# Earlier value copies, later FFN weights, ternary pieces and low parts on POOL, and a reordered last step, in a one-layer transformer

## Chip, core and metric

The kernel runs on one core of a Trainium2 chip. The metric is device time in microseconds (us). The engines are PE (TensorE matmul, with PEld for its weight loads), DVE (VectorE), ACT (ScalarE), POOL (GpSimd) and SP (SyncE, which here only issues DMAs).

## The reference

A batch of 16 x 256 token ids goes through a token table (256 wide), an attention block and a feed-forward block, both with a layernorm in front and a residual around them. Attention mixes the 16 positions of each batch entry (16 heads of 16). The feed-forward weights are reduced to -1, 0 and 1.

```python
h = jnp.moveaxis(jnp.take(W, x, axis=1), 0, -1) + b          # (16, 256, 256)
n = layernorm(h)
q, k, v = split(n @ in_proj_weight.T + in_proj_bias)         # 16 heads of 16
h = h + (softmax(q @ k.T * 0.25) @ v) @ out_proj_weight.T + out_proj_bias
n = layernorm(h)
def ternary(w):
    scale = jnp.maximum(jnp.mean(jnp.abs(w)), 1e-08)
    return jnp.clip(jnp.round(w / scale), -1.0, 1.0)
h = h + gelu(n @ ternary(W1).T + b1) @ ternary(W2).T + b2    # W1: 1024x256, W2: 256x1024
```

## The kernel before

**Tiling.** The 4096 tokens are cut into 16 chunks of 256 tokens (two tiles of 128). Attention works chunk by chunk. The feed-forward block works on blocks of two chunks (512 tokens): block m holds chunks 2m and 2m+1. fp32 operands of the large products are split into a high and a low f16 part, which ACT (high) and DVE (low, the difference) write.

**Steps.** Each engine has an order of its own, written out by hand, and semaphores tie the orders together. After a start for chunk 0, a step s does: scores, softmax and context of chunk s; queries, keys and values of chunk s+1; the first layernorm of chunk s+3; and from step 3 on, in odd steps, the up projection of block (s-3)/2 with its gelu, and in even steps the down projection of block (s-4)/2. Odd steps end with `scores` of an even step, even ones with `scores` of an odd one. Behind step 15 stands a tail: the down part of block 6, the up part of block 7, its down part.

**Names.** `values_placed(c)` on SP copies the values of chunk c (`v_sb`, written by ACT at line 808) in four DMAs to the block-diagonal `v_x` that `contexts(c)` on PE reads; it sits in SP's queue among the prefills of `hid` rows, the loads of w1 and w2 (1 MB each) and the DMA transposes `n1_turned` and `n2_turned` (line 242 and 253). `high_part1/2` (ACT, lines 766 and 772) and `low_part1/2` (DVE, lines 418 and 450) write the two parts of a chunk's normalised rows; both must be there before SP turns them. `normalise1/2` (DVE, lines 405 and 444) need `rstd` from POOL (`deviation1/2`, lines 311 to 323). POOL also issues the table gathers (`gather`, line 303) and two accumulating DMAs a chunk.

**Ternary weights.** ACT takes magnitudes of w1 and w2 into `sizes`, which lies in the memory of `act`, and signs into `t12`; `ternary(j)` (DVE, line 497) turns one of 8 pieces of 512 columns into -1, 0 or 1 with one instruction: pieces 0 to 3 are w1's, 4 to 7 w2's. The first four stand at the end of step 2, the others in step 3. `parts(m, f)` (DVE, lines 563 and 567) splits gelu's output for the down projection, `finish` (line 576) adds the residual into `y`, and `idle(n)` issues n matmuls on `ones` that nothing reads.

## Time and profile before

| | |
|---|---|
| median of 3 runs | 318.19 us (317.12 to 318.95) |
| the profiled execution: its own time | 319.27 us |
| the profiled execution: span | 317.5 us |
| busy in the span: PE, DVE, ACT, POOL | 274.8, 254.8, 213.1, 119.2 us |
| instructions | 9534 |

The profiled execution is one run, 1.08 us above the median; 1.77 us of its time lie outside the span. Busy time says how loaded an engine is on average; since the steps have different limits, what an edit is worth is read from the stretch in which it lies, by the idle time in front of an instruction and what ended it (the square brackets in the timelines below).

### The profile page before, as it was taken

The page shows a single profiled execution, that of the slowest core. Times are in us where ns is not written, and L with a number is a line of the kernel's source. Part 1 is how long each engine was busy: PE and PEld are TensorE (multiplying, and loading weights), DVE is VectorE, ACT ScalarE, POOL GpSimd, SP SyncE. Part 2 cuts the span into 40 slices and gives each one's busy share as a digit, 9 for nine tenths or more (in the row PEclk, how much of TensorE's full clock was granted, in tenths as well). Part 3 has the DMA queues.
Part 4 walks back from the last instruction along what each step waited for, and adds up shares of the span by engine and source line. Part 5 has one row for each costly group of instructions (what it writes and reads, how often), then busy time and mean ns, then how long its engine had stood idle before and what let it go on. Part 6 is the DMA issues. An engine that isn't in the chain of part 4 may idle for free.

```text
span 317.5 us, 9534 instructions
## 1 busy us (share of the span) xinstructions
PE 274.8 (87%) x3910; PEld 209.1 (66%) x3910; DVE 254.8 (80%) x504; ACT 213.1 (67%) x364; POOL 119.2 (38%) x133
## 2 busy tenths in 40 slices
PE   8979497883986899989998999899989999586796
PEld 8967386773455685778577857785778578334555
DVE  2876297979399978999899989998998798839473
ACT  5442529985594829894989498949894988345080
POOL 2868054895523526262626262222221111111100
PEclk9997699999699799999999999999999999889999
DMA  7559454999652867959785976657555513322602
GB/s 250 113 134 329 103 114 69 143 161 199 129 85 53 149 86 172 133 95 142 172 131 95 143 160 96 118 72 166 68 102 75 133 36 70 92 42 35 125 7 68
DMA packets 53258, 37.03 MB, mean 117 GB/s; under 512 B 33632, under 2 KB 46176, under 8 KB 52960
## 3 DMA queue, kind: packets, MB, share of 16 engines
q1 hardware_dynamic: 43136, 22.97, 34.4%
q0 software_dynamic: 9216, 12.59, 27.5%
q10 hardware_dynamic: 864, 0.88, 0.8%
q8 instruction: 31, 0.51, 0.7%
q14 instruction: 11, 0.09, 0.1%
HBM read 16.23 MB, written 4.19 MB: 64 GB/s over the span
## 4 chain that ended last, share of the span: by engine, by line
PE 29%; DVE 24%; issue 10%; ACT 7%; DMA 1%; SPq 0%; ACTq 0%; DVEq 0%
PE ps L932 29%; DVE row_max L456 4%; DVE w L563 3%; ACT act L828 2%; DVE prob_t L466 2%; DVE w L567 2%; DVE shifted L460 2%; ACT L828 2%; DVE n L444 1%; DVE stats L430 1%; DVE hid L424 1%; ACT k_x L799 1%; DVE n_parts L450 1%; DVE n L405 1%; DVE n_parts L418 1%
## 5 line engine op out<-in xcount | busy, mean ns | idle before, releaser
L932 PE MATMUL ps<-n_t,t 128*128 128x512 f16 x256 | 62.2, 394 | 12.4 <-DMA n_t<-n_parts 7.8
L932 PE MATMUL ps<-t,w 128*128 128x256 bf16 x512 | 61.2, 277 | 2.7 <-DVE w L567 2.7
L799 ACT ACTIVATE k_x<-ps,cols_sb,k_down 128x256 f32<-128x256 f32 x124 | 59.8, 569 | 2.3 <-PE ps L932 2.3
L303 POOL DMA_INDIRECT hid<-in_table,idx_sb x32 | 52.6, 1644 | 13.9 <-issue 8.5
L932 PEld LDWEIGHTS ps<-t,w 128*128 128x128 f16 x512 | 50.3, 99 | 10.7 <-DVE w L567 3.2
L932 PEld LDWEIGHTS ps<-n_t,t 128*128 128x128 bf16 x256 | 24.8, 101 | 41.6 <-DMA n_t<-n_parts 8.4
L828 ACT ACTIVATE act<-ps,cols_sb 128x512 f32<-128x512 f32 x64 | 41.2, 701 | 12.3 <-PE ps L932 11.9
L567 DVE TENSOR_TENSOR w<-act,w 128x512 f16<-128x512 f32 x64 | 42.7, 682 | 2.6 <-ACT w L836 1.5
L932 PE MATMUL ps<-n_t,w_hi 128*128 128x256 f16 x256 | 38.5, 273 | 1.7 <-DVE hid L424 1.4
L335 POOL DMA_DIRECT2D hid<-in_rows x16 | 16.3, 1022 | 57.6 <-DVE n L444 57.6
L319 POOL TENSOR_SCALAR var<-mom 128x2 f32<-128x2 f32 x16 | 5.8, 362 | 84.8 <-DVE mom L436 84.8
L785 ACT ACTIVATE q_t<-ps,cols_sb,w_down 128x256 f32<-128x256 f32 x32 | 16.4, 568 | 26.7 <-PE ps L932 26.7
L932 PE MATMUL ps<-v_x,prob_t 128*32 128x68 f32 x1024 | 20.3, 235 | 13.8 <-DVE prob_t L466 9.6
L778 ACT ACTIVATE prob<-shifted 128x1024 f32<-128x1024 f32 x16 | 16.9, 1057 | 21.3 <-DVE shifted L460 20.7
L932 PEld LDWEIGHTS ps<-v_x,prob_t 128*32 128x32 f32 x1024 | 17.8, 116 | 19.3 <-issue 14.8
L932 PEld LDWEIGHTS ps<-n_t,w_hi 128*128 128x128 f16 x256 | 24.1, 98 | 6.8 <-issue 3.7
L932 PE MATMUL ps<-ones 128*128 128x128 f32 x174 | 24.1, 298 | 1.0 <-DVE ones L597 1.0
L932 PE MATMUL ps<-n_t,w_lo 128*128 128x256 f16 x128 | 24.4, 273 | 0.0
L932 PEld LDWEIGHTS ps<-ones 128*128 128x128 f32 x174 | 23.2, 214 | 1.2 <-DVE ones L597 1.0
L330 POOL DMA_DIRECT2D hid<-bo_all x16 | 22.9, 1453 | 0.0
L456 DVE TENSOR_REDUCE row_max<-ps 128x32 f32<-128x1024 f32 x16 | 19.5, 1218 | 4.2 <-PE ps L932 4.2
L932 PE MATMUL ps<-w_hi,n_t 128*128 128x256 f16 x128 | 21.0, 291 | 1.8 <-ACT q_t L785 1.8
(86 smaller groups left out, 483.3 us busy)
## 6 DMA issues: line engine op xcount, KB each, us to landing
v_x<-v_sb SPq DMA_DIRECT2D x64, 68.0 KB, 3.3
hid<-in_rows SPq DMA_DIRECT2D x16, 256.0 KB, 4.6
hid<-bo_all POOLq DMA_DIRECT2D x16, 256.0 KB, 5.8
hid<-in_rows POOLq DMA_DIRECT2D x16, 256.0 KB, 4.5
out<-y SPq DMA_DIRECT2D x14, 256.0 KB, 2.3
w<-in_w SPq DMA_DIRECT2D x2, 1024.0 KB, 7.4
n_t<-n_parts SPq DMA_TRANSPOSE x56, 3.3
hid<-in_table,idx_sb POOLq DMA_INDIRECT x32, 5.1
```

Of the source, the lines that this page charges most:

```text
L303: nc.gpsimd.indirect_dma_start(hid[:, tile(c, t)], None, table, bass.IndirectOffsetOnAxis(ap=idx_sb[:, c * T + t:c * T + t + 1], axis=0), ...
L330: nc.gpsimd.dma_start(hid[:, chunk(c)], bo_all[:], accum_op=ALU.add).then_inc(bo_added[c % 4], 16)
L335: nc.gpsimd.dma_start(hid[:, chunk(c)], rows[:, ROW_B2, :], accum_op=ALU.add)\
L456: nc.vector.tensor_reduce(row_max[:], by_head, X, ALU.max).then_inc(max_done, 1)
L460: nc.vector.tensor_tensor(shifted[:].rearrange("p r (h k) -> p r h k", k=32), by_head, row_max[:].unsqueeze(3).to_broadcast([P, HALVES, SW ...
L563: nc.vector.tensor_copy(act_hi[:, f, :], act[:, f, :]).then_inc(hi_cast, 1)
L567: nc.vector.tensor_tensor(act_lo[:, f, :], act[:, f, :], act_hi[:, f, :], ALU.subtract)\
L778: nc.scalar.activation(prob[:], shifted[:], ACT.Exp, scale=SCALE).then_inc(exp_done, 1)
L785: last = nc.scalar.activation(q_t[:, c % 2, g, :], ps[:, BANK_Q, g * CT:(g + 1) * CT], ACT.Identity, bias=cols_sb[:, COL_BQ + g:COL_BQ + g ...
L799: last = nc.scalar.activation(k_x[:, c % 2, g, h, :], ps[:, BANK_K, g * CT:(g + 1) * CT], ACT.Identity, bias=cols_sb[:, col:col + 1], scal ...
L828: nc.scalar.activation(act[:, f, :], ps[:, up_bank(m, f), :], ACT.Gelu, bias=cols_sb[:, COL_B1 + f:COL_B1 + f + 1]).then_inc(gelu_done, 1)
L932: return nc.tensor.matmul(o, l, r, start=start, stop=stop)
```

## The change

It moves instructions on all five queues and changes no arithmetic.

- Start: PE makes the values of chunk 0 right behind its queries, ACT copies them in front of the high part of chunk 1, and SP places them in front of prefill 4, w1, prefill 5, w2 and a prefill 6 that before stood later. In steps 0 to 2 `idle(3)` ahead of `turn_first` is gone and the `idle(3)` behind it is `idle(4)`.
- Ternary weights: w2's four pieces go to POOL, with two instructions a piece, ahead of `deviation2(2)`; `low_part2(1)` goes ahead of the limits and w1's pieces.
- `low_part1(c)` for chunks 6 to 15 goes from DVE to POOL, between `deviation2(s)` and `deviation1(s+4)`; those of chunks 4 and 5 stay on DVE.
- In odd steps 5 to 13 ACT makes the context's high part before the rows' high part, and DVE's `low_part2` goes behind `parts(m, 0)`. `low_context` moves a few places in steps 0 and 1.
- Step 15 and tail: `finish` of block 5 goes ahead of `softmax_top(15)`; gelus 2 and 3 ahead of the context's high part; `normalise2(15)` and `low_part2(15)` go in between the last `parts` of block 6.

```diff
@@ sync
-            sp.wait_ge(gathered[2], 16 * T)
-            sp.dma_start(w12[:, 0, :], w1).then_inc(wff_landed[0], 16)
-            prefill(4)
-            prefill(5)
-            sp.dma_start(w12[:, 1, :], w2).then_inc(wff_landed[1], 16)
...
-            for s in range(-1, NC):
+            sp.wait_ge(gathered[2], 16 * T)
+            values_placed(0)
+            prefill(4)
+            sp.dma_start(w12[:, 0, :], w1).then_inc(wff_landed[0], 16)
+            prefill(5)
+            sp.dma_start(w12[:, 1, :], w2).then_inc(wff_landed[1], 16)
+            prefill(6)
+            for s in range(NC):
@@ gpsimd
+            def low_part1(c):
+                pool.wait_ge(n1hi_ready, c - BY_PE + 1)
+                nc.gpsimd.tensor_tensor(n1_parts[:, c % 2, :, 1, :], n1[:], n1_parts[:, c % 2, :, 0, :], ALU.subtract)\
+                    .then_inc(n1lo_ready, 1)
+
+            def ternary_down():
+
+                pool.wait_ge(sign_ready, 2)
+                pool.wait_ge(limit_ready, 2)
+                for j in range(N_PIECES // 2):
+                    at = slice(j * PIECE, (j + 1) * PIECE)
+                    nc.gpsimd.tensor_scalar(sizes[:, 1, at], sizes[:, 1, at], limit[:, 1:2], None, ALU.is_gt)\
+                        .then_inc(large_ready, 1)
+                    pool.wait_ge(large_ready, j + 1)
+                    nc.gpsimd.tensor_tensor(t12[:, 1, at], sizes[:, 1, at], t12[:, 1, at], ALU.mult)\
+                        .then_inc(tern2_ready, 1)
...
             add_output_bias(5)
+            ternary_down()
             for s in range(3, NC):
                 if s == 3:
                     deviation2(s - 1)
...
                 deviation2(s)
+                if live(s + 3):
+                    low_part1(s + 3)
                 if live(s + 4):
                     deviation1(s + 4)
@@ vector
                     if m == 0 and f == 0:
-                        dve.wait_ge(tern_ready, N_PIECES)
+                        dve.wait_ge(tern_ready, N_PIECES // 2)
+                        dve.wait_ge(tern2_ready, N_PIECES // 2)
...
+            low_part2(1)
             limits()
             for j in range(N_PIECES // 2):
                 ternary(j)
-            low_part2(1)
-            low_part1(5)
 
             for s in range(3, NC):
                 m, n = up_block(s), down_block(s)
+                if s == NC - 1:
+                    finish(down_block(s - 1), 0)
+                    finish(down_block(s - 1), 1)
                 softmax_top(s)
...
                     aggregate2(s - 1)
+                    low_part1(5)
...
-                    for j in range(N_PIECES // 2, N_PIECES):
-                        ternary(j)
                     parts(m, 0)
...
-                    low_part2(s - 1)
                     if live(s + 4):
                         aggregate1(s + 4)
                     parts(m, 0)
+                    low_part2(s - 1)
                     parts(m, 1)
...
-                if live(s + 3):
-                    low_part1(s + 3)
...
-            for f in range(3, FB):
-                parts(LAST - 1, f)
+            parts(LAST - 1, 3)
+            parts(LAST - 1, 4)
             normalise2(NC - 1)
+            parts(LAST - 1, 5)
             low_part2(NC - 1)
+            parts(LAST - 1, 6)
+            parts(LAST - 1, 7)
@@ scalar
             queries(0)
+            values(0)
             high_turned1(1)
-            values(0)
...
+                    if s == 2:
+                        signs(0)
+                    if s >= 1:
                         high_part1(s + 3)
                     if s == 1:
                         magnitudes(1)
                     if s == 2:
-                        signs(0)
                         signs(1)
...
                     gelu(m, 0)
-                    if s > 3:
+                    if s == NC - 1:
                         high_part2(s - 1)
                     gelu(m, 1)
+                    if s == NC - 1:
+                        gelu(m, 2)
+                        gelu(m, 3)
                     high_context(s)
-                    gelu(m, 2)
-                    gelu(m, 3)
+                    if 3 < s < NC - 1:
+                        high_part2(s - 1)
+                    if s < NC - 1:
+                        gelu(m, 2)
+                        gelu(m, 3)
...
-            for f in range(ON_ACT, FB):
+            for f in range(ON_ACT, FB - 1):
                 high_part(LAST - 1, f)
             high_part2(NC - 1)
+            high_part(LAST - 1, FB - 1)
@@ tensor
             queries(0)
+            values(0)
             turn_first(1)
...
-                    if s == 0:
-                        values(0)
...
-                    idle(3)
                     if s + 2 < BY_PE:
                         turn_first(s + 2)
-                    idle(3)
+                    idle(4)
```

The gelu of f = 4 (ACT) and the first down part (PE) now wait for POOL's pieces too. Three places, as the built programs have them (line, operation, out<-in, shape).

SP's queue in the start, before: line 232 and 235 load w1 and w2, 266 is `values_placed` (four DMAs), 219 a prefill.

```order
L219 DMA hid<-in_rows 128x512
L232 DMA w12<-in_w1 128x2048
L219 DMA hid<-in_rows 128x512 x2
L235 DMA w12<-in_w2 128x2048
L266 DMA v_x<-v_sb 32x2x272 x4
L219 DMA hid<-in_rows 128x512
```

The same place in the changed kernel, where 262 is `values_placed`:

```order
L220 DMA hid<-in_rows 128x512
L262 DMA v_x<-v_sb 32x2x272 x4
L220 DMA hid<-in_rows 128x512
L274 DMA w12<-in_w1 128x2048
L220 DMA hid<-in_rows 128x512
L276 DMA w12<-in_w2 128x2048
L220 DMA hid<-in_rows 128x512
```

The placing of chunk 0 moved ahead of both weights and of prefills 4 and 5.

POOL's queue around the end of step 2 and in step 3, before: gather 8, an output bias, `deviation2(2)`, gather 9.

```order
L303 DMA hid<-in_table,idx_sb 128x256 x2
L330 DMA hid<-bo_all 128x512
L319 TENSOR_SCALAR var2<-mom2 128x2
L323 TENSOR_TENSOR rstd2<-var2,expo 128x2
L303 DMA hid<-in_table,idx_sb 128x256 x2
L335 DMA hid<-in_rows 128x512
L330 DMA hid<-bo_all 128x512
L319 TENSOR_SCALAR var2<-mom2 128x2
```

The changed kernel from w2's third piece on (two more such pairs stand ahead of these rows, right behind the output bias):

```order
L352 TENSOR_SCALAR act<-act,limit 128x512
L355 TENSOR_TENSOR t12<-act,t12 128x512
L352 TENSOR_SCALAR act<-act,limit 128x512
L355 TENSOR_TENSOR t12<-act,t12 128x512
L322 TENSOR_SCALAR var2<-mom2 128x2
L326 TENSOR_TENSOR rstd2<-var2,expo 128x2
L306 DMA hid<-in_table,idx_sb 128x256 x2
L338 DMA hid<-in_rows 128x512
L333 DMA hid<-bo_all 128x512
L322 TENSOR_SCALAR var2<-mom2 128x2
L326 TENSOR_TENSOR rstd2<-var2,expo 128x2
L343 TENSOR_TENSOR n1_parts<-n1,n1_parts 128x2x256
```

Eight instructions of 512 columns stand ahead of `deviation2(2)`, and one, `low_part1(6)`, behind `deviation2(3)`.

DVE behind step 15, before: `parts` 2 and 3 of block 6, the low parts of 4 to 7, `normalise2(15)`, `low_part2(15)`, `finish`.

```order
L563 CAST w12<-act 128x512
L567 TENSOR_TENSOR w4<-act,w12 128x512
L563 CAST w12<-act 128x512
L567 TENSOR_TENSOR w4<-act,w12 128x512 x5
L444 TENSOR_SCALAR n2<-hid,mom2,rstd2 128x256 x2
L450 TENSOR_TENSOR n2_parts<-n2,n2_parts 128x2x256
L576 TENSOR_TENSOR y<-ps,hid 128x512 x2
```

In the changed kernel:

```order
L587 CAST w12<-act 128x512
L591 TENSOR_TENSOR w4<-act,w12 128x512
L587 CAST w12<-act 128x512
L591 TENSOR_TENSOR w4<-act,w12 128x512 x2
L467 TENSOR_SCALAR n2<-hid,mom2,rstd2 128x256 x2
L591 TENSOR_TENSOR w4<-act,w12 128x512
L473 TENSOR_TENSOR n2_parts<-n2,n2_parts 128x2x256
L591 TENSOR_TENSOR w4<-act,w12 128x512 x2
L600 TENSOR_TENSOR y<-ps,hid 128x512 x2
```

`normalise2(15)` stands three low parts earlier, `low_part2(15)` two.

## Rows read from the trace of the kernel before

**Rows 1.** The profile's page, part 1: busy time, share of the span, instructions.

```profile
PE 274.8 (87%) x3910; PEld 209.1 (66%) x3910; DVE 254.8 (80%) x504; ACT 213.1 (67%) x364; POOL 119.2 (38%) x133
```

**Rows 2.** Timeline of PE, 20 to 42 us: start, duration, instruction, [idle before, its end].

```profile
20.13 0.38 PE L932 MATMUL ps<-n_t,w_lo 128*128 128x256 f16 x2
...
24.65 1.04 PE L932 MATMUL ps<-w_hi,n_t 128*128 128x256 f16 x4
...
35.89 2.04 PE L932 MATMUL ps<-v_x,prob_t 128*32 128x68 f32 x64 [4.24 <-DMA v_x<-v_sb]
...
41.06 0.41 PE L932 MATMUL ps<-mr_bf,ml_bf 64*32 64x512 bf16 x8
```

**Rows 3.** Timeline of ACT, 27 to 37 us.

```profile
27.30 0.60 ACT L808 ACTIVATE v_sb<-ps 128x512 f32<-128x512 f32 x1 [4.73 <-PE ps L932]
...
31.02 0.60 ACT L849 ACTIVATE n_t<-ps 128x512 f16<-128x512 f32 x1 [2.18 <-PE ps L1097]
...
34.21 1.97 ACT L799 ACTIVATE k_x<-ps,cols_sb,k_down 128x256 f32<-128x256 f32 x4
```

**Rows 4.** Timeline of SP's queue, from 27 us.

```profile
27.92 3.88 SPq L266 DMA_DIRECT2D v_x<-v_sb  x4
```

**Rows 5.** Timeline of DVE in the start.

```profile
28.87 1.25 DVE L466 STREAM_TRANSPOSE prob_t<-prob 128x1024 f32<-128x1024 f32 x1 [0.94 <-ACT prob L778]
```

**Rows 6.** A pair of steps: length, busy us (PE, PEld, DVE, ACT, POOL), clock, DMA, GB/s.

```profile
178.56:210.20 31.64, 29.83 (x465) 22.36 (x464) 29.50 (x58) 25.23 (x45) 11.57 (x15) 1.00 0.66 116
```

**Rows 7.** Timeline of DVE, end of step 2 and step 3.

```profile
70.20 2.75 DVE L497 SCALAR_TENSOR_TENSOR t<-act,limit,t 128x512 bf16<-128x512 f32 x4 [2.16 <-ACT t L844]
72.88 0.68 DVE L450 TENSOR_TENSOR n_parts<-n,n_parts 128x512 f16<-128x512 f32 x1
...
87.30 0.73 DVE L444 TENSOR_SCALAR n<-hid,mom,rstd 128x256 f32<-128x256 f32 x2
...
88.59 2.73 DVE L497 SCALAR_TENSOR_TENSOR t<-act,limit,t 128x512 bf16<-128x512 f32 x4
```

**Rows 8.** Timeline of PE at the first up projection.

```profile
79.99 1.89 PE L932 MATMUL ps<-n_t,t 128*128 128x512 f16 x4 [5.49 <-DMA n_t<-n_parts]
```

**Rows 9.** Timeline of POOL, end of step 2 and step 3.

```profile
74.42 1.54 POOL L330 DMA_DIRECT2D hid<-bo_all  x1
79.93 0.23 POOL L319 TENSOR_SCALAR var<-mom 128x2 f32<-128x2 f32 x1 [3.97 <-DVE mom L436]
```

**Rows 10.** Timelines of PE, ACT and DVE in a pair of later steps.

```profile
169.39 1.17 PE L932 MATMUL ps<-v_x,prob_t 128*32 128x68 f32 x64 [1.04 <-DVE prob_t L466]
...
186.35 0.62 ACT L772 ACTIVATE n_parts<-n 128x512 f16<-128x512 f32 x1
...
188.10 0.69 DVE L490 TENSOR_TENSOR ctx_lo<-ctx_t,ctx_hi 128x512 f16<-128x512 f32 x1 [0.87 <-ACT ctx_hi L816]
...
194.33 0.68 DVE L418 TENSOR_TENSOR n_parts<-n,n_parts 128x512 f16<-128x512 f32 x1
```

**Rows 11.** Timelines of PE and DVE in step 15 and the tail.

```profile
275.67 5.30 PE L932 MATMUL ps<-n_t,t 128*128 128x512 f16 x16 [3.28 <-DVE y L576]
...
300.77 7.08 PE L932 MATMUL ps<-n_t,t 128*128 128x512 f16 x32 [2.31 <-DMA n_t<-n_parts]
```

**Rows 12.** DVE in the same stretch.

```profile
276.05 1.25 DVE L466 STREAM_TRANSPOSE prob_t<-prob 128x1024 f32<-128x1024 f32 x1
...
291.21 3.10 DVE L567 TENSOR_TENSOR w<-act,w 128x512 f16<-128x512 f32 x5
...
295.65 0.69 DVE L450 TENSOR_TENSOR n_parts<-n,n_parts 128x512 f16<-128x512 f32 x1 [0.69 <-ACT n_parts L772]
```

**Rows 13.** Timeline of POOL, 193 to 196 us: one operation twice.

```profile
193.86 1.15 POOL L323 TENSOR_TENSOR rstd<-var,expo 128x2 f32<-128x2 f32 x1
...
195.29 0.71 POOL L315 TENSOR_TENSOR rstd<-var,expo 128x2 f32<-128x2 f32 x1
```

**Rows 14.** One group by line and shape, whole span: busy us, mean ns | idle before.

```profile
L303 POOL DMA_INDIRECT hid<-in_table,idx_sb x32 | 52.6, 1644 | 13.9 <-issue 8.5 <-DMA hid<-in_rows 5.4
```

More of the change, by code:

```diff
@@ L150, in build @@
                              "bv_rep_ready", "bvo_done", "bo_ready"))
-        (abs_ready, abs_total, limit_ready, sign_ready, tern_ready) = (
-            sem(n) for n in ("abs_ready", "abs_total", "limit_ready", "sign_ready", "tern_ready"))
+        (abs_ready, abs_total, limit_ready, sign_ready, tern_ready, large_ready, tern2_ready) = (
+            sem(n) for n in ("abs_ready", "abs_total", "limit_ready", "sign_ready", "tern_ready", "large_ready",
+                             "tern2_ready"))
         (stats1_done, moments1, var1_ready, rstd1_ready, n1_ready, n1hi_ready, n1lo_ready) = (
@@ L495, in ternary @@
                 if at == 0:
-                    dve.wait_ge(sign_ready, w + 1)
+                    dve.wait_ge(sign_ready, 1)
                 nc.vector.scalar_tensor_tensor(part, sizes[:, w, at:at + PIECE], limit[:, w:w + 1], part,
@@ L632, in _ @@
             low_weight(3)
-            low_context(0)
             statistics1(3)
             aggregate1(3)
+            low_context(0)
             softmax_top(1)
@@ L646, in _ @@
             statistics1(4)
-            low_context(1)
             aggregate1(4)
             normalise2(0)
+            low_context(1)
             statistics1(5)
@@ L683, in _ @@
                         normalise1(s + 3)
-                else:
+                elif s < NC - 1:
                     finish(down_block(s - 1), 0)
@@ L824, in gelu @@
                 if m == 0 and f == 4:
-                    act_e.wait_ge(tern_ready, N_PIECES)
+                    act_e.wait_ge(tern2_ready, N_PIECES // 2)
                 if m >= 1:
@@ L1060, in down_part @@
                         if m == 0 and t == 0:
-                            pe.wait_ge(tern_ready, N_PIECES)
+                            pe.wait_ge(tern2_ready, N_PIECES // 2)
                         if m < LAST:
```

## The prediction

> **What bounds the kernel now.** I read the page's busy times first: PE is busy 87% and DVE 80% of the span [rows 1]. No engine is full, so I read the timelines of PE and DVE for the waits and asked who ends each. The reader should see four kinds.
>
> In the start PE idles 4.24 us until the block-diagonal values of chunk 0 have landed, and begins `contexts(0)` at 35.89 [rows 2], although the transposed probabilities were ready at 28.87 + 1.25 = 30.12 [rows 5]. SP began to issue these copies only at 27.92 [rows 4], since ACT wrote `v_sb` at 27.30 [rows 3], since PE made the values from 24.65 on, behind the scores [rows 2]. Issue to use took 35.89 - 27.92 = 7.97 us, at most 7.8 of it flight, beside w1 and w2. Behind the idle stretch the 64 matmuls of the contexts take 2.04 us, in a later step 1.17 [rows 2, 10].
>
> At the first up projection PE idles 5.49 us for transposed rows [rows 8]: DVE stood 2.16 us waiting for ACT's signs, spent 2.75 us on w1's pieces, and only at 72.88 wrote `low_part2(1)`, which SP needs [rows 7].
>
> A later pair of steps lasts 31.64 us, of which PE is busy 29.83 at full clock and idle 1.81 [rows 6]: 1.04 us for DVE before the contexts of the even step, and the rest in smaller gaps. DVE waits 0.87 us for ACT's high context part in the odd one; DVE also does `low_part1` there, 0.68 us, right in front of the softmax [rows 10]. So odd steps are bound by DVE, and PE has 1.81 us to give.
>
> In step 15 PE waits 3.28 us for `y` (DVE did the softmax first), and in the tail 2.31 us for the turned rows of chunk 15 [rows 11].
>
> **Start.** PE can make the values of chunk 0 from 20.13 + 0.38 = 20.5 on [rows 2]; 24 matmuls took 24.65 to 27.1, the time at which ACT stopped waiting (27.30 less latency) [rows 2, 3], so about 2.0 to 2.4 us. `v_sb` is ready near 23.2, 4.7 us earlier. `turn_first(1)` slides by about 1.3 us into the gap in which PE waited for keys, at no cost. With the same flight of 7.8 us the values land at 31.0, with a lighter load near 29. The exponential no longer stands behind `v_sb`, so the probabilities are ready at 29.7 instead of 30.12. But scores(1) is then held by another chain: ACT's high part of chunk 2 began at 31.02, and the last key copy ended at 34.21 + 1.97 = 36.2, 5.2 us later [rows 3]. PE gets to `turn_first(2)` about 2.4 us sooner (values gone from in front of it, idle(3) gone), so ACT's chain ends near 33.8. Contexts and values, now as short as in later steps, fit in front of that. scores(1) starts at 34.3 instead of 41.06 [rows 2]: 6.8 us. Even values that land at 31.0 change this by 0.1 only. Removed idle(3) in step 1 brings about 0.5 more. What is passed in SP's queue: prefills 4 and 5, w1 and w2, some 5 us later than before. gather(4) on POOL waits for prefill 4 until about 31, and `deviation1(3)` behind it ends near 35.8, needed at 38: covered by 2 us. w1 is first read about 46. **Term: -7.3**; from -5 (transfers late by 2 us) to -8.
>
> **Step 2 to 4.** `low_part2(1)` ahead of the wait and w1's pieces comes 4 to 5 us earlier, but SP is busy with the values of chunk 3, so the turned rows land 3.7 us earlier; PE's 5.49 us shrink to about 2. `normalise2(2)` could then begin 5.5 us sooner than 87.30 [rows 7]. It can't, as I read it: `deviation2(2)` is now queued on POOL behind w2's eight instructions. POOL is free at 74.42 + 1.54 = 76.0 and had waited 3.97 us there before [rows 9]; counted without the earlier 7.3 us, it begins at 76.0, works T, and takes 1.0 for the deviation. DVE's two normalises (1.3 us from 87.30 to 88.59) follow, then `parts(0,0)`, which before began after w2's pieces at 88.59 + 2.73 = 91.3 [rows 7]. So the gain there is 91.3 - (76.0 + T + 1.0 + 1.3) = 13.0 - T, and 0.6 more where `low_part1(6)` leaves DVE. ACT's gelus 4 to 7 and the first down part wait for POOL too, but come later than that.
>
> T is the disputed cost: no row shows POOL on 512 columns. Below: eight times DVE's 0.68 for such a shape [rows 10], 5.4. Above: eight times POOL's costliest instruction, 1.64 [rows 14], 13.1. The first instruction of each pair has one tensor input and the second two and hangs on it; between the ends I take 1.1 each, 9 us, a little below the middle. **Term: 13.6 - 9 = -4.6**; from -0.5 to -8.2. This gate, not PE's clock, then sets step 3.
>
> The Trainium skill ("GPSIMD Engine Reference", Elementwise, side-by-side cycle accounting) puts two-input elementwise work on POOL at about 2.6 cycles an element at 1.2 GHz and one-input work near one; an estimate from that page is 1.2 us and 0.6 us with some fixed cost, T near 8 and a term of -5.6.
>
> **Pairs of later steps.** Leaving DVE, `low_part1` gives 0.62 (five such instructions take 3.10 [rows 12]) in the odd step; in the even one DVE waits for PE anyway. The high context part comes one ACT instruction (0.62 long, about 0.5 in a row [rows 10]) sooner, which DVE's wait of 0.87 gives back; `low_part2` behind `parts(m, 0)` keeps its own high part from becoming the wait. Together 1.1 us, within the 1.81 that PE idles [rows 6]. Four pairs (steps 5 to 12) have both: **-4.5**; steps 13 and 14 have no `low_part1`, PE sets them, and the earlier context part closes most of its smaller gaps (0.77 = 1.81 - 1.04): **-0.6**. Bounds: 0 and 1.81 a pair. On POOL the low part stands between the two deviations, and `deviation1(s+4)` is late by it; from its row's start at 195.29 [rows 13] to the use at about 199 there is room for some 3 us. SP's transposes of chunk s+3 come 1 to 2 us later, needed a step later.
>
> **Step 15 and tail.** `finish` first lets PE begin the up projection when scores(15) end, near 272.4 instead of 275.67, without the slow 5.30 us for 16 matmuls [rows 11]. The contexts then wait for probabilities ready, as before, near 277.3 [rows 12] instead of standing behind the ups until 280.9: 3.4 us. In the tail `normalise2(15)` stands three low parts earlier, and the chain behind it (ACT's high part, `low_part2(15)`, the transposes) moves with it: 3 x 0.62 = 1.9 [rows 12]; PE's 2.31 us shrink by that [rows 11], and the low parts 6 and 7, now later than PE would like, cost nothing until PE has done the other six. **Term: -5.2**; from -2.5 to -5.6 (3.28 + 2.31).
>
> **Sum.** 7.3 + 4.6 + 4.5 + 0.6 + 5.2 = 22.2. From the profiled execution's own 319.27: 297.1. The median is 1.08 lower, so its counterpart is 296.0; I say 296.5.
>
> **Rivals.**
> *POOL too slow or in DVE's way.* In the trace one `rstd` took 1.15 us, begun while DVE worked on operands in SBUF (a low part at 194.33), and ended as that did, at 195.01; the next, beside a DVE instruction on PSUM, took 0.71 [rows 10, 13]. So the two do hold each other up. If this stretches T to 13 and each later pair loses 0.6: 4 + 2.4 less, 303. Against it: POOL's new instruction in the odd step falls on DVE's softmax, which reads PSUM. The Trainium skill ("SBUF — State Buffer", Who interferes with whom) says that a DVE instruction with two SBUF inputs and a GpSimd instruction that reads SBUF block each other whole; the 0.44 us here agree.
> *The start's transfers.* Four megabyte-scale loads follow the values; if gather(4) or the placing of chunk 1 lands 3 us late, the start gives 4 instead of 7.3: 300.
> *Slower than before.* One mechanism: POOL's two-input instruction at over about 4.3 us. Then T is 26 and costs 17 against my 9, and each low part is 1.3 or more late at `normalise1`, 1.3 in each of four pairs: 22 lost, 318; at 5 us, 324. That is 2.6 times the costliest row of POOL.
> *It does not do what it says.* Waits only move and all lands within 0.5%: 317 to 320. Each stall removed has its next limit computed above, which speaks against it.
>
> **Chances.** The forecast as laid out, 292 to 301: 0.55. POOL slow or contending, 301 to 305: 0.18. Start transfers late, 299 to 303: 0.15. Better than 292, POOL fast: 0.04. Nothing: 0.03. Slower: 0.03. The rest, 305 to 316: 0.02. Range 291.5 to 303.5. 0.5% (1.6 us) is about what a measurement of this kernel can tell: faster 0.94, same 0.03, slower 0.03.
>
> **What would show it.** Right: `contexts(0)` starts near 30 with no wait for `v_x`, and scores(1) near 34.3; POOL's eight instructions last about 9 us and `normalise2(2)` waits for POOL; a pair of steps 30.5 us instead of 31.64; PE's waits of 3.28 and 2.31 under 1.5 each. Wrong: a wait of PE or POOL for a DMA between 28 and 42 us; DVE low or cast instructions well over 0.7 us beside POOL's; DVE waiting for `rstd1` or for POOL's low part in the later steps; a pair still at 31.6.

## The result and the profile after

The changed kernel took **304.64 us**, the median of four runs (302.26 to 306.05); the kernel before, run beside it, 318.45. The ratio is 0.9553, with a 95% interval of 0.9507 to 0.9599: 14 us less, where 22 had been forecast (296.5 us). 304.64 is outside the range (291.5 to 303.5). Every ratio here compares only executions within 1.5% of the fastest of their kernel; the medians and ranges take in all.

The profiled execution has a span of 304.2 us against 317.5. The page, part 1, answers [rows 1]:

```profile
PE 270.7 (89%) x3898; PEld 206.3 (68%) x3898; DVE 247.5 (81%) x490; ACT 211.8 (70%) x364; POOL 143.8 (47%) x151
```

**The start.** Timeline of PE; it answers [rows 2].

```profile
29.45 1.16 PE L967 MATMUL ps<-v_x,prob_t 128*32 128x68 f32 x64 [0.24 <-DVE prob_t L489]
...
33.60 0.41 PE L967 MATMUL ps<-mr_bf,ml_bf 64*32 64x512 bf16 x8
...
46.47 2.04 PE L967 MATMUL ps<-v_x,prob_t 128*32 128x68 f32 x64 [6.01 <-DMA v_x<-v_sb]
```

`contexts(0)` starts at 29.45 instead of 35.89 and does not wait for its values; scores(1) start at 33.60 instead of 41.06. That is the forecast. But the third row is new: `contexts(1)` waits 6.01 us for the values of chunk 1. SP's queue over the same stretch:

```profile
22.75 3.90 SPq L262 DMA_DIRECT2D v_x<-v_sb  x4
...
27.34 0.60 SPq L274 DMA_DIRECT2D w<-in_w  x1
...
28.54 0.86 SPq L276 DMA_DIRECT2D w<-in_w  x1
...
34.54 3.32 SPq L262 DMA_DIRECT2D v_x<-v_sb  x4
```

w1 and w2, a megabyte each, are issued between the two placings of values. The trace gives 8.9 and 13.3 us from issue to landing for them (median 11.1), so at least one is still under way when SP issues chunk 1's copies at 34.54 to 37.86; PE can go on at 46.47.

**Step 3.** Timelines of POOL, DVE and ACT; they answer [rows 7, 9].

```profile
73.36 2.54 POOL L352 TENSOR_SCALAR act<-act,limit 128x512 f32<-128x512 f32 x1
75.98 1.16 POOL L355 TENSOR_TENSOR t<-act,t 128x512 bf16<-128x512 f32 x1
77.13 1.99 POOL L352 TENSOR_SCALAR act<-act,limit 128x512 f32<-128x512 f32 x1
...
85.20 1.15 POOL L355 TENSOR_TENSOR t<-act,t 128x512 bf16<-128x512 f32 x1
86.32 0.22 POOL L322 TENSOR_SCALAR var<-mom 128x2 f32<-128x2 f32 x1
```

```profile
76.10 1.59 DVE L441 TENSOR_TENSOR n_parts<-n,n_parts 128x512 f16<-128x512 f32 x1
...
87.39 0.73 DVE L467 TENSOR_SCALAR n<-hid,mom,rstd 128x256 f32<-128x256 f32 x2 [6.48 <-POOL rstd L326]
88.04 0.92 DVE L428 TENSOR_SCALAR n<-hid,mom,rstd 128x256 f32<-128x256 f32 x2
88.88 0.41 DVE L587 CAST w<-act 128x512 f16<-128x512 f32 x1
```

```profile
88.16 0.63 ACT L798 ACTIVATE n_parts<-n 128x512 f16<-128x512 f32 x1 [6.91 <-DVE n L467]
```

POOL's eight instructions last from 73.36 to 86.32, 13.0 us instead of 9, and `deviation2(2)` stands behind them. `normalise2(2)` has waited 6.48 us for it, ACT as long for `normalise2(2)`, and scores(4) start at 90.66 behind 5.59 us of idle PE. `parts(0,0)` comes at 88.88 instead of 91.3.

**A pair of later steps**, for [rows 6]: length, busy us (PE, PEld, DVE, ACT, POOL), clock, DMA, GB/s.

```profile
165.20:195.70 30.50, 29.76 (x465) 22.19 (x464) 28.27 (x57) 25.10 (x45) 15.10 (x18) 1.00 0.74 132
```

The ends of this window were set by hand. Between the same instructions as in [rows 6], from one softmax to the next but one (171.78 to 202.44), the pair lasts 30.66 us, against 31.67 before.

**Step 15 and tail**, PE, for [rows 11]:

```profile
263.45 3.63 PE L967 MATMUL ps<-n_t,t 128*128 128x512 f16 x16 [0.50 <-DMA n_t<-n_parts]
268.29 1.19 PE L967 MATMUL ps<-v_x,prob_t 128*32 128x68 f32 x64 [1.21 <-DVE prob_t L489]
...
278.29 0.39 PE L967 MATMUL ps<-t,w 128*128 128x256 bf16 x2 [2.38 <-DVE w L591]
279.35 8.07 PE L967 MATMUL ps<-t,w 128*128 128x256 bf16 x58 [0.67 <-DVE w L591]
287.26 7.07 PE L967 MATMUL ps<-n_t,t 128*128 128x512 f16 x32
```

**Where the time came from.** DVE's `row_max(s)`, the first instruction of each softmax, is a good milestone. Its start in both traces, and in four of the kernels below:

| step | before | after | gain | forecast gain | weights_on_act | act_queue_dve_ternary | act_queue_dev2_between | ternary_in_gap |
|---|---|---|---|---|---|---|---|---|
| 1 | 42.48 | 35.01 | 7.5 | 6.8 | 35.04 | 35.16 | 34.81 | 34.68 |
| 2 | 56.83 | 54.69 | 2.1 | 7.3 | 49.88 | 49.78 | 51.01 | 51.78 |
| 3 | 74.08 | 70.42 | 3.7 | | 65.96 | 66.31 | 66.77 | 67.12 |
| 4 | 98.34 | 95.18 | 3.2 | | 88.54 | 90.26 | 89.92 | 87.57 |
| 5 | 115.23 | 110.44 | 4.8 | 11.9 | 105.40 | 105.52 | 105.19 | 102.83 |
| 13 | 241.90 | 232.98 | 8.9 | 16.4 | 227.94 | 228.06 | 227.77 | 225.42 |
| span | 317.5 | 304.2 | 13.3 | 22.2 | 297.7 | 297.5 | 298.9 | 295.8 |

So 5.2 us are missing from step 2 on, another 1.9 up to step 5 (4.8 - 2.1 = 2.7 instead of 4.6), and the last 1.8 in small pieces behind it. From step 5 to 13 the changed kernel and the four experiments take 122.5 to 122.6 us each, the kernel before 126.7. One caution: the last four kernels have the same instructions up to step 2, and their `row_max(2)` still lies between 49.78 and 51.78. A milestone can move by 2 us from one execution to another, so a stretch between two milestones says more than the place of one. The theories to test: **(Q)** the values of chunk 1 are late because they stand in SP's DMA queue behind w1 and w2; **(T)** the second loss is POOL's slow work in front of `deviation2(2)`. Their rivals: the transfers only share bandwidth, and step 4 is held by something else.

### The profile page after: what moved, and what is told of

The parts are those of the page before. It is cut to its first block, busy times and chain, and to the rows that moved or that the text cites. A ratio compares the mean times of both kernels' runs of the same rounds, so it can differ in the third digit from the quotient of the medians.

```text
span 304.2 us, 9516 instructions
## 1 busy us (share of the span) xinstructions
PE 270.7 (89%) x3898; PEld 206.3 (68%) x3898; DVE 247.5 (81%) x490; ACT 211.8 (70%) x364; POOL 143.8 (47%) x151
## 3 DMA queue, kind: packets, MB, share of 16 engines
HBM read 16.23 MB, written 4.19 MB: 67 GB/s over the span
## 4 chain that ended last, share of the span: by engine, by line
PE 31%; DVE 26%; issue 15%; POOL 12%; ACT 8%; DMA 5%; SPq 2%; DVEq 0%; ACTq 0%; POOLq 0%
PE ps L967 30%; DVE row_max L479 4%; POOL hid L306 4%; DMA hid<-in_rows 3%; DVE w L587 3%; DVE prob_t L489 3%; DVE shifted L483 2%; POOL act L352 2%; ACT k_x L825 2%; DMA w<-in_wv 2%; DVE stats L453 2%; DVE hid L447 2%; ACT L854 2%; POOL t L355 2%; DVE n L428 1%
## 5 line engine op out<-in xcount | busy, mean ns | idle before, releaser
L967 PE MATMUL ps<-n_t,t 128*128 128x512 f16 x256 | 58.9, 380 | 3.5 <-DMA n_t<-n_parts 3.5
L854 ACT ACTIVATE act<-ps,cols_sb 128x512 f32<-128x512 f32 x64 | 40.5, 704 | 9.1 <-PE ps L967 9.1
L967 PE MATMUL ps<-n_t,w_hi 128*128 128x256 f16 x256 | 39.3, 277 | 0.4 <-DVE n_t L435 0.3
L338 POOL DMA_DIRECT2D hid<-in_rows x16 | 17.0, 1060 | 39.4 <-DVE n L467 39.4
L967 PE MATMUL ps<-v_x,prob_t 128*32 128x68 f32 x1024 | 19.5, 229 | 11.6 <-DMA v_x<-v_sb 6.0
L804 ACT ACTIVATE prob<-shifted 128x1024 f32<-128x1024 f32 x16 | 16.9, 1057 | 18.3 <-DVE shifted L483 17.4
L967 PEld LDWEIGHTS ps<-v_x,prob_t 128*32 128x32 f32 x1024 | 17.1, 112 | 16.8 <-issue 10.2
L333 POOL DMA_DIRECT2D hid<-bo_all x16 | 23.6, 1497 | 0.0
L967 PE MATMUL ps<-ones 128*128 128x128 f32 x162 | 22.1, 297 | 1.0 <-DVE ones L621 1.0
L967 PE MATMUL ps<-w_hi,n_t 128*128 128x256 f16 x128 | 20.1, 282 | 2.6 <-ACT q_t L811 2.4
L967 PEld LDWEIGHTS ps<-ones 128*128 128x128 f32 x162 | 21.3, 212 | 1.1 <-DVE ones L621 1.0
## 6 DMA issues: line engine op xcount, KB each, us to landing
w<-in_w SPq DMA_DIRECT2D x2, 1024.0 KB, 11.1
```

Of the source, the lines that this page charges most:

```text
L333: nc.gpsimd.dma_start(hid[:, chunk(c)], bo_all[:], accum_op=ALU.add).then_inc(bo_added[c % 4], 16)
L338: nc.gpsimd.dma_start(hid[:, chunk(c)], rows[:, ROW_B2, :], accum_op=ALU.add)\
L804: nc.scalar.activation(prob[:], shifted[:], ACT.Exp, scale=SCALE).then_inc(exp_done, 1)
L854: nc.scalar.activation(act[:, f, :], ps[:, up_bank(m, f), :], ACT.Gelu, bias=cols_sb[:, COL_B1 + f:COL_B1 + f + 1]).then_inc(gelu_done, 1)
L967: return nc.tensor.matmul(o, l, r, start=start, stop=stop)
```

## The experiments

Ratios are to the kernel before, with 95% intervals; 304.64 us is 0.9553. Edits are to the changed kernel, or to the experiment named with them; tail_alone edits the kernel before. The cuts leave out the semaphore waits that move with a piece of work.

**w2_late.**

```
             prefill(5)
-            sp.dma_start(w12[:, 1, :], w2).then_inc(wff_landed[1], 16)
...
                     values_placed(s + 1)
+                if s == 0:
+                    sp.dma_start(w12[:, 1, :], w2).then_inc(wff_landed[1], 16)
```

> Changed kernel, with only w2's load moved in SP's queue behind the placing of chunk 1's values. Theory A (the weights in front hold up those copies; PE's wait of 6.01 us for v_x of chunk 1 comes from that): the wait is under 1 us, contexts(1) start near 41, and the time falls by 4 to 6 us from 304.6, to about 299.5, less if POOL's pieces still decide step 3. Rival (the weights only fill a gap: the next wait, for POOL's pieces, absorbs it): contexts(1) early, but the time within 1.5 us of 304.6.

Measured: 301.74 us (301.15 to 303.33), 0.9478 [0.9408, 0.9547]. PE, then DVE:

```profile
41.12 1.15 PE L968 MATMUL ps<-v_x,prob_t 128*32 128x68 f32 x64 [1.38 <-DMA v_x<-v_sb]
```

```profile
49.15 0.75 DVE L413 BATCH_NORM_STATS2 stats<-hid 128x6 f32<-128x256 f32 x2 [2.85 <-DMA hid<-in_table,idx_sb]
```

The wait of 6.01 us fell to 1.38, and `contexts(1)` starts 5.35 us earlier. Not all of it reaches the end: now the gather of chunk 5 is late by 2.85 us, a wait that the first had covered. `row_max(4)` is 4.0 us earlier than in the changed kernel. The wait missed the forecast of under 1 us, and the time fell by 2.9 us, less than the 4 to 6 expected; the two intervals overlap a little (0.9507 is the lower end of the changed kernel's).

**weights_on_act.** Both loads leave SP's queue, and go out from ScalarE's.

```
-            sp.dma_start(w12[:, 0, :], w1).then_inc(wff_landed[0], 16)
...
-            sp.dma_start(w12[:, 1, :], w2).then_inc(wff_landed[1], 16)
...
                     exponentials(s)
+                    if s == 0:
+                        act_e.dma_start(w12[:, 0, :], w1).then_inc(wff_landed[0], 16)
+                        act_e.dma_start(w12[:, 1, :], w2).then_inc(wff_landed[1], 16)
```

> Changed kernel with the loads of w1 and w2 issued from ACT's queue behind the exponential of chunk 0, at about the same time (28 us); SP's queue holds only prefills and copies. Theory Q (the copies of chunk 1 queue behind the weights in one DMA queue, in order): the wait of 6.01 us falls under 1.5. Theory B (the 16 DMA engines are shared and the bytes in flight decide, whatever the queue): the wait stays at 4 or more. ACT pays about 1 us for the two issues either way.

Measured: 300.49 us (299.66 to 301.26), 0.9437 [0.9374, 0.9501]. ACT's queue, SP's queue, then PE:

```profile
26.70 0.33 ACTq L890 DMA_DIRECT2D w<-in_w  x1
27.06 0.53 ACTq L891 DMA_DIRECT2D w<-in_w  x1
```

```profile
34.28 2.89 SPq L262 DMA_DIRECT2D v_x<-v_sb  x4
```

```profile
42.39 1.16 PE L968 MATMUL ps<-v_x,prob_t 128*32 128x68 f32 x64 [1.04 <-DMA v_x<-v_sb]
```

This is the run that separates queue from bandwidth. The two loads are issued a little earlier (w1 by 0.6 us, w2 by 1.5) and take the same 9.0 and 13.3 us; chunk 1's copies are issued at the same time (34.28 against 34.54). Beyond that only the queue differs, and `contexts(1)` starts 4.1 us earlier, with a wait of 1.04 us instead of 6.01.

One trace makes the effect look cleaner than it is. The other traces that have the loads in one or the other queue spread more. With them in SP's (also ternary_on_dve and low_part1_on_dve) `contexts(1)` starts at 45.72 to 46.57 behind waits of 5.65 to 6.69 us. With them in ACT's, in this and four later experiments, it starts at 42.19 to 43.38, and in three of those PE still waits 2.74 to 3.39 us for the copies (in pool_fixed_limit it starts at 44.34, held up by DVE's rows and not by the copies). With w2 issued behind the copies (w2_late, both) it starts at 41.12 and 40.67. So theory Q is shown for the larger part. The rest, 1.1 to 2.7 us between the second group and the third, is what w2 still costs the copies from another queue; that this is shared bandwidth is argued, not shown. The Trainium skill ("DMA: Bandwidth & Descriptors", Queues, rings and completion order) says that SP and ACT have a ring each on every one of the same 16 DMA engines, and that an engine takes up the descriptors of a ring in their order; the later start with all loads in SP's queue agrees.

`row_max(4)` comes at 88.54, 6.6 us earlier than in the changed kernel, but `row_max(5)` at 105.40 only 5.0 earlier, of the 7.1 that were missing there. The 1.6 between is TensorE's clock, as the part on steps 2 to 4 below shows.

**ternary_on_dve and both.** The pieces of w2 back on DVE, as in the kernel before, alone and with w2_late's edit.

```
-            ternary_down()
...
                     normalise1(s + 3)
+                    for j in range(N_PIECES // 2, N_PIECES):
+                        ternary(j)
                     parts(m, 0)
```

> Changed kernel, with w2's four ternary pieces back on DVE behind normalise1(6), as before the change; all else as changed. Theory A (POOL's 13 us of pieces ahead of deviation2(2) decide step 3): DVE's wait of 6.48 us for the reciprocal deviation goes, 2.7 us of pieces come back, the softmax of step 4 comes about 3.5 us sooner, time about 301. Rival (the pieces on POOL cost nothing that DVE would not cost too): 304 to 307.

Measured: 304.13 us, but the runs lie between 297.74 and 307.18, too far apart for a ratio. The trace has no wait for POOL any more; `row_max(4)` is at 93.14 (changed kernel 95.18), 2.0 us earlier where 3.5 were expected, and it was 1.0 earlier at `row_max(3)` already. Inconclusive by time, so theory T is not tested by this run.

> Changed kernel with both edits, w2's load late and w2's pieces on DVE. If the two losses are independent and follow one another: about 5 + 3.5 us, near 296, which is what the prediction had. If one hides the other: no better than the better of the two alone.

Measured: 300.63 us (297.72 to 301.87), 0.9416 [0.933, 0.9502], against 0.9478 of w2_late: the intervals overlap. `row_max(5)` is at 105.87 (w2_late 106.42). The two gains don't add up to the 296 us of the first expectation; by time it is no better than w2_late, as the second has it.

**act_queue_dve_ternary and act_queue_dev2_between.** The pieces are taken from POOL, or left there with `deviation2(2)` in their middle, both upon weights_on_act. The second's edit:

```
-            ternary_down()
+            ternary_down((0, 1))
...
                 if s == 3:
                     deviation2(s - 1)
+                    ternary_down((2, 3))
```

> w1 and w2 issued from ScalarE's queue (as in weights_on_act, 300.49 us) and the ternary pieces of w2 back on VectorE. The theory that POOL's eight instructions (12.1 us) hold deviation2(2) and with it step 4 for 2.6 us: that wait goes, VectorE takes 4 instructions of 0.68 to 1.3 us instead, partly in a gap: 299.3 us, as both stood 1.1 us under w2_late. Rival: TensorE's granted clock, which falls to 1.2 GHz behind the waits of steps 3 and 4, takes what is gained: 300.5 us.

> w1 and w2 from ScalarE's queue, the ternary pieces of w2 on POOL, with deviation2(2) between the second and the third of the four pairs of instructions instead of behind all of them. If deviation2(2)'s place in POOL's queue is what the pieces cost, the wait of normalise2(2) for POOL (2.60 us in weights_on_act, 6.48 in the changed kernel) falls under 0.3 us with the work still on POOL, and the time to 298 us, at or under that of act_queue_dve_ternary. Rival: the pieces cost by their reads of SBUF beside VectorE's and by tern2_ready for down(0): normalise2(2) comes early, but step 4 does not start earlier than in weights_on_act by more than 0.5 us, and the time stays at 300.5.

Measured: 300.97 us, 0.9443 [0.9377, 0.9508], and 300.99 us, 0.9481 [0.9434, 0.9527]. No gain on weights_on_act (0.9437), though the wait of 2.60 us that `normalise2(2)` had for POOL there is gone in both. So the place of `deviation2(2)` in POOL's queue is not by itself what costs. DVE in act_queue_dve_ternary:

```profile
76.19 0.36 DVE L491 RECIPROCAL row_inv<-ps 128x32 f32<-128x32 f32 x1 [3.55 <-PE ps L968]
...
81.12 2.73 DVE L517 SCALAR_TENSOR_TENSOR t<-act,limit,t 128x512 bf16<-128x512 f32 x4
83.95 0.43 DVE L583 CAST w<-act 128x512 f16<-128x512 f32 x1
...
90.26 1.19 DVE L476 TENSOR_REDUCE row_max<-ps 128x32 f32<-128x1024 f32 x1
```

From 79.22 to 90.26 DVE has no gap: 2.73 us of pieces stand in a chain that leads to the softmax, while the 3.55 us before it were idle. In act_queue_dev2_between the pieces are on POOL, but beside them DVE slows. DVE, then POOL:

```profile
78.85 1.81 DVE L466 TENSOR_SCALAR n<-hid,mom,rstd 128x256 f32<-128x256 f32 x2
80.58 1.10 DVE L427 TENSOR_SCALAR n<-hid,mom,rstd 128x256 f32<-128x256 f32 x2
83.56 0.44 DVE L586 CAST w<-act 128x512 f16<-128x512 f32 x1 [1.89 <-issue]
```

```profile
82.22 1.16 POOL L353 TENSOR_TENSOR t<-act,t 128x512 bf16<-128x512 f32 x1
```

The two normalises last from 78.85 to 81.68, 2.8 us, against 1.4 in act_queue_dve_ternary, and `parts(0,0)` then waits 1.89 us more. The trace doesn't name for what, but the kernel does: the first `parts` waits for the semaphore of all four pieces (`tern2_ready`), and POOL's last product ends at 82.22 + 1.16 = 83.38, 0.18 us ahead of the cast at 83.56. So POOL's work still held DVE, at another place, as the rival had it.

Between weights_on_act and act_queue_dve_ternary the clock hides a difference: `row_max(4)` is 1.7 us later in the second, `row_max(5)` only 0.1, since the stretch between them takes 16.9 us in the first and 15.3 in the second.

**ternary_in_gap.** If that reading is right, the pieces cost nothing in DVE's idle 3.55 us. On act_queue_dve_ternary:

```
                     aggregate2(s - 1)
                     low_part1(5)
+                    for j in range(N_PIECES // 2, N_PIECES):
+                        ternary(j)
...
                     normalise1(s + 3)
-                    for j in range(N_PIECES // 2, N_PIECES):
-                        ternary(j)
```

> w1 and w2 from ScalarE's queue, and w2's four ternary pieces on VectorE, now behind low_part1(5) and ahead of scale_context(3), where VectorE waited 3.55 us for TensorE in act_queue_dve_ternary, instead of behind normalise1(6), where they stood in front of parts(0,0). If VectorE's chain from the contexts of step 3 to softmax_top(4) is what holds step 4 there (11 us without a gap, 2.73 of them the pieces), the pieces become free and row_max(4) comes 2 to 2.7 us earlier (90.3 to about 88), the time to 298.5 us. Rival: TensorE (its wait for the turned rows ahead of the first up projection, the stretch at 1.2 GHz behind it, and the up and down projections that follow) sets the start of step 5 in all these versions, which is 105.2 to 105.9 us in four of them whatever POOL and VectorE do: row_max(5) stays at 105 and the time at 300.5.

Measured: **296.83 us** (294.97 to 297.71), 0.9308 [0.927, 0.9346], the lowest ratio of all. DVE and the pieces' new place:

```profile
73.36 2.73 DVE L517 SCALAR_TENSOR_TENSOR t<-act,limit,t 128x512 bf16<-128x512 f32 x4
76.83 0.36 DVE L491 RECIPROCAL row_inv<-ps 128x32 f32<-128x32 f32 x1 [0.74 <-PE ps L968]
...
81.26 0.42 DVE L583 CAST w<-act 128x512 f16<-128x512 f32 x1
...
87.57 1.19 DVE L476 TENSOR_REDUCE row_max<-ps 128x32 f32<-128x1024 f32 x1
```

`row_max(4)` comes 2.7 us earlier, as does `row_max(5)`, though `row_max(3)` was 0.8 later. The stretch from step 3 to step 4 is 3.5 us shorter: 2.8 of it lies behind DVE's low context part, where the pieces had been, 0.7 ahead of it. The rival, TensorE as the limit of steps 3 to 5, is out. PE still waits 4.19 us for the turned rows ahead of the first up projection, longer than before the edit (3.38), with the time 4 us shorter.

**gap_and_turn_first.** SP's `prefill(9)` behind `n2_turned(1)` as well.

```
+                if live(s + 7) and s != 2:
                     prefill(s + 7)
                 if live(s - 1):
                     n2_turned(s - 1)
+                if s == 2:
+                    prefill(s + 7)
```

> As ternary_in_gap, with SP's prefill(9) of step 2 behind the turning of chunk 1's rows instead of in front. If TensorE's wait of 3.3 us for these rows is what sets steps 3 to 5, the transposes are issued 0.6 us earlier and without the prefill's 256 KB beside them: the wait falls by 0.6 to 2 us, row_max(5) and the time by as much, to 299 or, with the free pieces, 297 us. Rival: the transposes cost the same 2.4 us each whatever runs beside them: the wait falls by at most 0.6 and the time by no more than can be measured.

Measured: 296.50 us (295.37 to 298.14), 0.9324 [0.9286, 0.9362]: the same as without. In the profiled execution the first up starts 2.6 us earlier behind a wait of 2.33 us (4.19), but `row_max(5)` only 1.5, of which 0.7 stood at step 3 already. The wait fell as the first theory had it; in the time no gain is shown.

**pool_fixed_limit**, upon weights_on_act. A fixed number stands in place of the computed limit, so w2's ternary values are others than the reference's.

```
-    sizes[:, 1, at], limit[:, 1:2], None, ALU.is_gt
+    sizes[:, 1, at], 0.01, None, ALU.is_gt
```

> weights_on_act with the fixed number 0.01 in place of the computed limit of w2 in POOL's comparison (so w2's ternary values are others than the reference's); all else the same. If it is the limit held per partition that makes POOL's comparison of 128x512 take 1.56 us, against 1.16 for its two-input product, the comparison falls under 1.0 us and the eight instructions from 12.1 to under 10 us. Rival: the comparison costs the same with a constant, and only the first, dearer one (2.55 us) and contention vary: 12.0 us.

One execution, 302.13 us. POOL:

```profile
71.16 2.52 POOL L350 TENSOR_SCALAR act<-act 128x512 f32<-128x512 f32 x1
73.76 1.17 POOL L353 TENSOR_TENSOR t<-act,t 128x512 bf16<-128x512 f32 x1
74.91 1.48 POOL L350 TENSOR_SCALAR act<-act 128x512 f32<-128x512 f32 x1
```

The eight take 12.3 us (12.1 with the computed limit). The comparisons behind the first take 1.48, 1.49 and 1.93 us here, and 1.56 three times in weights_on_act: the rival holds, a limit held per partition costs 0.1 us at most.

**low_part1_on_dve.**

```
                 deviation2(s)
-                if live(s + 3):
-                    low_part1(s + 3)
...
                     parts(m, 2)
+                if live(s + 3):
+                    low_part1(s + 3)
```

> The changed kernel with low_part1 of chunks 6 to 15 back on VectorE, behind parts(m, 2); the changed order of ScalarE and the rest stay. If VectorE's chain sets the length of a pair of steps, as the prediction's term for the pairs has it, one instruction of 0.62 us more in it makes each of the four middle pairs 0.6 us longer (30.5 to about 31.1 in the window of two steps that measured 30.50), 2.4 in all, and with steps 4, 5 and 12 to 14 about 3: 304.6 + 3 = 307.5 us. Rival: TensorE (busy 29.76 of the 30.50 us) sets the pair and the gain came from ScalarE's order: the pairs stay within 0.15 us and the time at 304.6.

Measured: 307.80 us (306.57 to 309.95), 0.9701 [0.9652, 0.975]. The pair from `row_max(8)` to `row_max(10)`, in the changed kernel and in this one:

```profile
156.48:187.15 30.67, 29.93 (x467) 22.36 (x465) 28.44 (x58) 25.10 (x46) 16.86 (x19) 1.00 0.72 132
```

```profile
157.33:188.60 31.27, 29.93 (x466) 22.35 (x464) 29.61 (x59) 25.11 (x46) 14.87 (x17) 1.00 0.74 133
```

0.60 us a pair with PE's busy time unchanged: DVE sets the pair, as forecast. From step 5 to 13 it is 2.4 us in four pairs. TensorE as the limit is out. The medians differ by 3.2 us (the ratios by 4.7), the spans of the two traces by 1.7; what the time has beyond the pairs is not located.

**tail_alone**, upon the kernel before: the edits of step 15 and the tail (in the diff of the change), nothing else.

> The kernel before with only the edits of step 15 and the tail (block 6's finishes ahead of softmax_top(15), gelus 2 and 3 ahead of high_context(15), normalise2(15), low_part2(15) and high_part2(15) ahead of the last parts of block 6). By the prediction 5.2 us less (3.4 and 1.9); between the traces of before and after the time from scores(15) to the last up fell by 4.1 us. So 315.0 us, ratio 0.987. Rival: these edits pay only with low_part1 gone from VectorE's queue and the earlier high part, so that half of it stays: 317 us.

Measured: 313.82 us (312.68 to 314.92), 0.9878 [0.9836, 0.992], 1.2% or 3.9 us less. PE:

```profile
272.66 3.63 PE L943 MATMUL ps<-n_t,t 128*128 128x512 f16 x16 [0.35 <-DMA n_t<-n_parts]
...
288.42 8.17 PE L943 MATMUL ps<-t,w 128*128 128x256 bf16 x58 [0.67 <-DVE w L567]
296.43 7.07 PE L943 MATMUL ps<-n_t,t 128*128 128x512 f16 x32
```

The wait of 3.28 us falls to 0.35 and that of 2.31 us goes also without the other edits, and the last up starts at 296.43 instead of 300.77. The forecast of 315.0 us holds within 1.2, and the rival (317) is out.

## Why the prediction was wrong, step by step

**Start: right where it was worked out, and 5 us too good behind it.** scores(1) at 34.3 was forecast, 33.60 came, by the path described (values earlier, `contexts(0)` near 30 without a wait). The step that failed is the reading of SP's queue. The text counted what chunk 0's values and gather(4) lose or gain by the new order, and did not ask what stands behind w1 and w2. That is the placing of chunk 1, with w2 issued 6 us ahead of it in the same queue. The rival "the start's transfers" named it, at 3 us; it cost 5.2. Moved to another queue, the same two loads let `contexts(1)` start 2.3 to 4.4 us earlier. The text also speaks of four megabyte-scale loads; the order shows two of 1 MB and three prefills of 256 KB.

**Steps 2 to 4: the term of 4.6 was 2.7 in the changed kernel, and its size T was off.** T was 13.0 us instead of 9. The product is about as assumed (1.16 against 1.1), the comparison is not (1.56 to 2.54 against 1.1). The estimate from the Trainium skill ("GPSIMD Engine Reference", Elementwise, side-by-side cycle accounting) fits the first (1.2) and not the second (0.6); four of each are 7.2 us, where the prediction wrote 8. So the bound of "eight times POOL's costliest instruction", 13.1, is where T came out, and the rival "POOL too slow" was right in it.

With T = 13.0 the formula 13.6 - T leaves 0.6, in two parts, and so it came. At `parts(0,0)`, where it leaves nothing, the gain grew only from step 2's 2.1 us to 2.5 (88.88 against 91.42). From there to `row_max(4)` it grew by 0.6, the place of `low_part1(6)`. The other 1.6 us came from a step that no term held: from `row_max(4)` to `row_max(5)` the kernel before took 16.9 us, the changed one 15.3. In it lie PE's contexts and the down matmuls behind them. Before, then after:

```profile
104.44:110.67 6.23, 6.23 (x97) 4.96 (x97) 5.85 (x11) 5.30 (x12) 3.79 (x3) 0.73 0.97 172
```

```profile
101.28:105.88 4.60, 4.60 (x97) 4.14 (x97) 4.23 (x8) 3.86 (x10) 3.80 (x3) 1.00 0.88 138
```

Before, PE had idled 3.96 us ahead of them, and the granted clock over them is 0.73, a mixture of 1.2 and 2.4 GHz; after, it had idled 1.58 us and the clock stayed at 1.00 (2.4 GHz). The difference is 1.63 us. The slow form comes back in weights_on_act (idle 2.11 us, clock 0.72, 6.20 us) and not in act_queue_dve_ternary (idle 3.36 us, contexts and downs in 1.16 and 3.67 us), so the idle time ahead of them does not decide it alone, and what does stays open. This gain was luck: nothing in the change aimed at it.

The formula's other reading, that a faster POOL would mend the term, was not tried by any run. What the experiments show is that taking the pieces off POOL and putting them late on DVE gave nothing, and neither did `deviation2(2)` between them. The prediction had DVE's 2.73 us of pieces as part of the old chain and POOL as the only way to get them off it. Moving them 7.8 us ahead on DVE itself brought 4 us. The gap was there in the kernel before, in a row of DVE's timeline in step 3 that the prediction did not weigh:

```profile
83.92 0.36 DVE L471 RECIPROCAL row_inv<-ps 128x32 f32<-128x32 f32 x1 [4.09 <-PE ps L932]
```

4.09 us idle, with 2.73 us of pieces standing 4.7 us behind it [rows 7].

**POOL in DVE's way: seen, smaller.** DVE's `low_part1(5)` took 1.59 us instead of 0.68 beside POOL's product, so the rival's mechanism is there. In the later steps, where it was priced at 0.6 a pair, no such loss shows: the pairs missed their forecast by 0.1.

**Pairs: right.** 1.1 us a pair were forecast, 1.0 measured (31.67 to 30.66); 4.1 us from step 5 to 13 against 4.5. Undone, `low_part1` costs 0.60 a pair against 0.62. Steps 13 and 14 gave 0.2 instead of 0.6.

**Step 15 and tail: nearly right.** From `row_max(15)` (272.44, 263.30) to the end of the span it gained 4.2 us, alone 3.9, against 5.2 (the tail_alone figure is by time; its trace has 4.3). The contexts of step 15 start 5.0 us behind `row_max(15)` instead of 8.5: 3.5, against 3.4 forecast. The other 1.9 gave 0.7: PE's wait before the last ups is gone, but the 58 down matmuls of block 6 ahead of them take 8.07 us instead of 6.51 (in tail_alone 8.17), and 2.31 - 1.56 is the 0.7 that is left. The window over them in the changed kernel has a granted clock of 0.84, so part of it ran at 1.2 GHz; the kernel before has 1.00 from 283 to 300 us:

```profile
280.00:288.00 8.00, 8.00 (x60) 6.42 (x59) 4.28 (x8) 1.15 (x2) 0.94 (x1) 0.84 0.50 96
```

They stand behind waits of 2.38 and 0.67 us for DVE's low parts, which the kernel before has too (2.00 and 0.67), so why the clock fell here stays open.

**The sum.** 5.2 (queue) + 1.9 (steps 2 to 4) + 0.4 + 0.4 (later steps) + 1.0 (tail) are the 8.9 us missing in the traces (22.2 - 13.3). Without the 1.6 us that the clock gave back, the second loss would be 3.5, near the 4 that the rival had for T = 13. Both rivals that named the first two came true together, which the text's chances, one rival at a time, left out, and which the range did not hold. ternary_in_gap, which mends the first two, has a span 21.7 us below the kernel before, where 22.2 were forecast. That it comes near the forecast is in part luck, since its pieces are on DVE and not on POOL.

## What to carry to other kernels

When a transfer is moved in a queue, list what stands behind it as well as what it passes: a late megabyte load hurts the small copy issued 6 us after it, and another engine's queue can free a good part of it. Before giving work to a slower engine, look for a gap of the same length in the fast engine's own timeline and move the work there. Compare stretches between milestones, and run the same code more than once before a milestone's shift of 1 or 2 us is called an effect. Price each operation of an engine by itself, and where only a far bound is known for one of them, let the forecast lie nearer to that bound.

## What was not expected of the hardware

- POOL's comparison of 128x512 f32 with one input took 1.56 us at the least with its computed limit, longer than its product of two inputs, 1.15. The first of a row took 2.52 to 2.55 us in the six traces that have it, with and without the limit read from memory. Why the first is dearer stays open.
- DVE's two normalises of chunks 2 and 6 took 2.8 us beside POOL's pieces in act_queue_dev2_between and 1.4 without them.
- Behind the 5.59 us in which PE was idle ahead of scores(4) the granted clock of the changed kernel is low:

```profile
90.60:97.00 6.40, 6.34 (x101) 4.85 (x102) 6.23 (x16) 5.34 (x10) 6.31 (x7) 0.67 0.95 141
```

0.67 over 6.4 us, so most of it at 1.2 GHz, with PE busy throughout: the 64 matmuls of the scores took 1.93 us there, 1.13 in the kernel before. Whether that cost time is not shown, since `row_max(4)` follows without a wait for PE.
